# Graph attention over 128 batches: the loop over steps written out, loads of x on another queue, and another order at the end

**Trace summary.** One profiled execution on the slowest core, in us unless ns is written; L12 is line 12 of the kernel. 1 busy time (PEld: TensorE's weight loads), 2 busy tenths in 40 slices (PEclk: granted clock), 3 DMA queues, 4 the chain that ended last, 5 costly groups with the idle time before them and its releaser, 6 DMA issues.

```text
span 1805.9 us, 49764 instructions
## 1 busy us (share of the span) xinstructions
PE 1759.8 (97%) x14916; PEld 1417.8 (79%) x14916; DVE 1463.0 (81%) x5774; ACT 1301.1 (72%) x5348; POOL 925.3 (51%) x1028
## 2 busy tenths in 40 slices
PE   9999999999999999999999999999999999999997
PEld 8888877777777777777777777777777777777786
DVE  7889688878788787887878878787887878888776
ACT  6777577767777676776767777677777767777766
POOL 5666455555555454554545555555454555555322
PEclk9999999999999999999999999999999999999999
DMA  7666556666666665666656665666666666655443
GB/s 201 167 180 182 160 163 171 166 169 167 173 160 177 166 164 161 167 169 169 158 164 169 169 171 159 168 175 162 165 171 164 175 159 179 175 160 157 129 124 94
DMA packets 216253, 296.97 MB, mean 164 GB/s; under 512 B 57360, under 2 KB 78096, under 8 KB 215952
## 3 DMA queue, kind: packets, MB, share of 16 engines
q1 hardware_dynamic: 198096, 260.86, 52.2%
q10 hardware_dynamic: 17856, 32.51, 8.1%
HBM read 127.40 MB, written 33.68 MB: 89 GB/s over the span
## 4 chain that ended last, share of the span: by engine, by line
PE 90%; SPq 3%; issue 2%; DVE 2%; ACT 1%; DMA 1%; POOL 0%; ACTq 0%; DVEq 0%; POOLq 0%
PE bank_a L499 12%; PE bank_a L498 12%; PE bank_a L500 12%; PE quad L514 7%; PE bank_c L498 7%; PE bank_o L557 7%; PE bank_b L498 6%; PE bank_c L500 6%; PE bank_b L500 6%; PE bank_b L499 6%; PE bank_c L499 6%; SPq L419 3%; ACT pr L745 1%; DMA xs<-in_x 1%; DVE blocks L1002 0%
## 5 line engine op out<-in xcount | busy, mean ns | idle before, releaser
L1183 POOL TENSOR_TENSOR pr<-pr,inv_live 128x512 f32<-128x512 f32 x381 | 455.0, 1209 | 820.2 <-DVE inv_live L989 819.7
L745 ACT ACTIVATE pr<-a,negmax 128x128 f32<-128x128 f32 x2032 | 790.8, 396 | 29.4 <-issue 27.8
L1002 DVE STREAM_TRANSPOSE blocks<-pr 128x1024 f32<-128x1024 f32 x252 | 313.7, 1245 | 172.6 <-POOL pr L1183 94.6
L1019 DVE CUSTOM_DVE_ANT_0 a<-quad,adj 128x128 f32<-128x128 f32 x2032 | 444.4, 284 | 0.9 <-PE quad L514 0.8
L745 ACT ACTIVATION_READ_ACCUMULATOR pr<-a,negmax 128x1 f32 x2032 | 394.8, 194 | 0.0
L1028 DVE TENSOR_REDUCE absmax<-a 128x8 f32<-128x1024 f32 x254 | 309.1, 1217 | 0.0
L793 ACT CAST o_hi<-bank_o 128x512 fp32r<-128x512 f32 x126 | 74.0, 588 | 271.9 <-PE bank_o L557 271.5
L498 PE MATMUL bank_c<-w_hi_v,h_hi 128*128 128x512 f32 x512 | 214.6, 419 | 0.0
L498 PE MATMUL bank_a<-w_hi_o,o_hi 128*128 128x512 f32 x500 | 198.1, 396 | 7.2 <-ACT qk L761 5.9
L500 PE MATMUL bank_c<-w_hi_v,h_lo 128*128 128x512 f32 x512 | 203.3, 397 | 0.0
L499 PE MATMUL bank_c<-w_lo_v,h_hi 128*128 128x512 f32 x512 | 201.8, 394 | 0.0
(11 more groups left out here) (127 smaller groups left out, 3239.8 us busy)
## 6 DMA issues: line engine op xcount, KB each, us to landing
prT<-blocks SPq DMA_DIRECT2D x2016, 64.0 KB, 2.5
xs<-in_x SPq DMA_DIRECT2D x64, 512.0 KB, 6.0
xTs<-in_xT SPq DMA_DIRECT2D x62, 512.0 KB, 4.3
rows<-in_x ACTq DMA_DIRECT2D x124, 256.0 KB, 4.5
out<-rows SPq DMA_DIRECT2D x124, 256.0 KB, 4.9
spread<-row_stats SPq DMA_DIRECT2D x62, 256.0 KB, 4.7
adjs<-in_adj SPq DMA_DIRECT2D x64, 128.0 KB, 3.6
pr<-in_L_gnn_Wq SPq DMA_DIRECT2D x4, 256.0 KB, 5.4
```

Source lines behind the costliest of these rows:

```text
L745: last = nc.scalar.activation(probs_of(b)[:, i, :], scores_of(b)[:, i, :], ACT.Exp, bias=negmax[:, b.parity, i:i + 1], scale=-1.0, accum_o ...
L1002: nc.vector.transpose(blocks[b.parity][:, :, heads, :].rearrange("p j h q -> p h j q"), pr[:, heads, :].rearrange("p h (j m) -> p h j m", ...
L1019: last = nc.vector.tensor_tensor_reduce(out=scores_of(b)[:, i, :], in0=quad[r][:, c, :], in1=adj2[:, b.parity, :], scale=-SCALE, scalar=3. ...
L1183: nc.gpsimd.tensor_tensor(probs_of(b)[:, heads, :], probs_of(b)[:, heads, :], inv_live[:, b.parity, heads].unsqueeze(2).to_broadcast([P, K ...
```

**Old kernel.**

| | before |
|---|---|
| time, median of 3 runs | 1808.1 us (1807.34 to 1811.85) |
| profiled execution | time 1808.06 us, span 1805.9 us |
| mean granted TensorE clock | 0.996 |
| busy: TensorE / VectorE / ScalarE / GpSimd | 1759.8 / 1463.0 / 1301.1 / 925.3 us |
| instructions | 49764 |
| instruction DMA queues | 2.28 MB and 1.33 MB, 0.6% and 0.3% of the engines' span |
| DMA share | 52.2% on the queue of most transfers |

**Task.**

```python
h = jnp.maximum(_layernorm(x, axis=-1), 0.0)
q, k, v = split_heads(h @ Wq.T), split_heads(h @ Wk.T), split_heads(h @ Wv.T)
bias = (adj + adj)[:, None]
a = jnp.einsum('bhnd,bhmd->bhnm', q, k) * scale + bias
row_nonzero = jnp.any(a != 0, axis=-1, keepdims=True)
a = jnp.where(row_nonzero, a, -jnp.inf)
p = softmax(a, axis=-1)            # rows of NaN become 0
o = jnp.einsum('bhnm,bhmd->bhnd', p, v)
out = x + o.reshape(B, N, D) @ Wo.T
```

**Patch.** Every engine's steps are written out from the first to the last but the three of `finish`, so no step has a symbolic index. From step 0 on, ScalarE issues the loads of x at the head of its step (before, SyncE did); batch 10's load moves to ScalarE's preamble. A half unit that is alone in its step goes to `bank_b` and not to `bank_a`, and the output rows of that step then wait for `bank_a`'s last reader. In `finish`, SyncE issues 12 of the 16 moves of the third last batch and ScalarE the other four, and the copies of high and low parts of the third last batch's output come earlier in the order of ScalarE and VectorE.

```diff
-    first = {-4: 6, -2: 8, 0: 10, 1: 12, 3: 14, 4: 16, 5: 18, 7: 20}
+    first = {-4: 6, -2: 8, 1: 12, 3: 14, 4: 16, 5: 18, 7: 20}
...
-    FIRST, LAST = QUADS_FROM // BODY, B // BODY - 2
+    LAST_BY_SP = 3 * Q
...
-            return [(Batch(0, LATE + s), c, None, (bank_a, bank_b)[k], 2 * (LATE - 5 - 11) + done + k + 1)
-                    for k, (s, c) in enumerate(units.get(t.number, []))]
+            here = units.get(t.number, [])
+            banks = (bank_a, bank_b) if len(here) == 2 else (bank_b,)
+            return [(Batch(0, LATE + s), c, None, banks[k], 2 * (LATE - 5 - 11) + done + k + 1)
+                    for k, (s, c) in enumerate(here)]
...
         def steps(eng, step, finish, first=-8):
-            for n in range(first, BODY * FIRST):
-                step(Batch(0, n))
-            with eng.Fori(FIRST, LAST, 1) as g:
-                for s in range(BODY):
-                    step(Batch(g, s))
-            for n in range(BODY * LAST, B - FINISH):
+            for n in range(first, B - FINISH):
                 step(Batch(0, n))
             finish(*(Batch(0, n) for n in range(B - FINISH - 3, B)))
...
-            def move_blocks(t):
+            def move_blocks(t, moves=MOVES):
                 sp.wait_ge(blocks_turned, t.count(2, 2))
-                for i, j in MOVES:
+                for i, j in moves:
...
             def step(t):
+                if t.number < 0:
+                    for b in pairs_loaded(t):
+                        load_x(b)
...
                 if ramp:
-                    for b in pairs_loaded(t):
-                        load_x(b)
...
                 if not ramp:
-                    for b in pairs_loaded(t):
-                        if b.within(B):
-                            load_x(b)
...
             def finish(u2, u3, u4, t, u, v):
                 store(u2)
-                move_blocks(t)
+                move_blocks(t, MOVES[:LAST_BY_SP])
...
-                    elif n == 0:
+                    elif bank is bank_a:
                         pe.wait_ge(y_done, t.count(1, -2))
...
-                        pe.wait_ge(qk_saved, number - 2)
+                        pe.wait_ge(qk_saved, number - len(units))
...
-                    if units:
+                    if units and units[0][3] is bank_b:
+                        pe.wait_ge(y_done, t.count(1, -2))
+                    elif units:
                         pe.wait_ge(qk_saved, units[0][-1])
...
+            def load_x(b):
+                act.wait_ge(stats_done, (b - 3).count(1, 1))
+                act.dma_start(xs[:, b.slots, :], x_of[b.group, :, b.pair, :]).then_inc(x_in[b.pair_place], 16)
...
             def step(t):
+                for b in pairs_loaded(t):
+                    if b.within(B):
+                        load_x(b)
                 if t.within(B):
                     exponentials(t, (3,))
...
+            def move_last_blocks(t):
+                act.wait_ge(blocks_turned, t.count(2, 2))
+                for i, j in MOVES[LAST_BY_SP:]:
+                    act.dma_start(prT[t.parity][BLK * j:BLK * j + BLK, i, :, :],
+                                  blocks[t.parity][BLK * i:BLK * i + BLK, j, :, :]
+                                  ).then_inc(blocks_moved[t.parity], 16)
...
                 exponentials(u, (2, 3))
+                move_last_blocks(t)
                 normalise_last(u)
                 exponentials(v, (0,))
                 save_pT(u, 0)
+                high_oT(t)
                 exponentials(v, (1, 2))
-                high_oT(t)
                 save_pT(u, 2)
...
+            load_x(b0 + 10)
             exponentials(b0, (0, 1))
...
                 save_pT(u, 1)
+                low_oT(t)
+                save_pT(u, 3)
                 reciprocals(v, 0)
                 live_rows_only(v, 0)
-                low_oT(t)
-                save_pT(u, 3)
                 row_absmax(v, 1)
```

More of the change, by code:

```diff
@@ L377, in load_x @@
                 if (b - 3).within(B):
[L378 to L381, removed]
+                    sp.wait_ge(h_normed if b.number < 2 * SLOTS else stats_done, (b - 3).count(1, 1))
                 sp.dma_start(xs[:, b.slots, :], x_of[b.group, :, b.pair, :]).then_inc(x_in[b.pair_place], 16)
```

**After the run.** New time over old: 0.9755, so faster.

The kernel after takes 1767.64 us (median of 4 runs, 1762.64 to 1769.06) against 1809.97 us (1807.34 to 1817.47, 4 runs): ratio 0.9755, 95% interval 0.9719 to 0.9791, 42.3 us less. The profiled execution took 1767.77 us (span 1766.0 us), that of before 1808.06 us: 40.3 us lie between the two traces, and they can be placed.

A forecast was written before the change was run, and what follows sets the result against it. The prediction took TensorE to bound the kernel. Its terms, 25.3 (loop) + 3 (half units) + 1.5 (moves at the end), made about 30 us of 1808, so 1778 us, range 1769 to 1792.

The forecast's parts named there:

- TensorE bounds the kernel: Written-out steps from 200 to 300 us: TensorE busy for all 100.00 us, all other engines with slack.
- the idle time which the profile puts down to "issue": In the loop, TensorE waits 15.8 us in 11 times ahead of the scores, 9.5 us in 8 ahead of the transposed output.
- written-out steps run without it: Writing the loop's steps out removes the waits for issue, since steps already written out show no such loss.
- the stretch from 200 to 300 us: Taken as already written out, with TensorE busy for all 100.00 us; the ground for putting the rival low.
- I put all 25.3 us down to the loop's jump: TensorE's issue waits in the loop: eleven back edges of twelve iterations cause them all; writing out gains 25.3 us.
- I count 3 us: Lone half units in the second bank remove most of the output rows' waits, 5.9 us in 4 times; 3 us counted.
- I count 0: Loads of x by ScalarE cost an engine that is not the limit and relieve SyncE; gain counted 0.
- I count 1.5: Tail, third last batch: four of sixteen moves on ScalarE's queue save about 2.5 us there, 1.5 us counted.
- The rival named ahead: Longer instruction stream reaches TensorE late: 1.44 us in every third of 96 steps, 46 us, 1824 us; put low, slower 0.03.

**Why the direction was right and the size too small.**

**Main cause.** TensorE's own back edge, the jump from the end of the loop's body to its beginning. With the steps written out and nothing else changed, the kernel went from 1823.1 to 1777.1 us on one chip, 46.0 of the 58.5 us that the whole change brings there. With the loop put back on TensorE alone it took 1793.4 us; with the loop put back on the four other engines and not on TensorE it took 1765.1 us, no more than the 1764.6 to 1767.6 us of the change as it is. At most edges TensorE stands still twice. Its instruction queue moves 21 more packets for eleven edges, and each of the stops, 61 in three traces, ended 1.2 to 2.0 us after a packet of instructions had landed: TensorE waits for its instructions.

**Right.** The forecast said that TensorE bounds the kernel, that the idle time which the profile puts down to "issue" (a wait for nothing that it shows) is the loop's jump, and that written-out steps run without it. All hold: the undisturbed step is 13.52 us before and after, and TensorE is busy for 1280 of 1280 us in the middle. One reading behind it was off: of the stretch from 200 to 300 us, called written out, only the part up to 262 us is; the rest is the first iteration of the loop, which has no back edge ahead of it. The conclusion stands, as TensorE is busy for all of it.

**The step that failed: "I put all 25.3 us down to the loop's jump" took the idle time in the profile's list of waits for the time lost.** The steps of the same trace were 34.85 us longer over the eleven edges. Two things were missing in the 25.3. The profile draws the last matmul before a stop as longer than it holds TensorE up, and so each stop is given 0.2 to 0.25 us less than it costs; at one edge the drawing accounts for 0.33 of 0.47 us. With the loop put back on all engines, 25.2 us of waits in 22 stops stood for 30.3 us of longer steps. And three of the eleven edges in the kernel before were followed by a stretch with a granted clock near half: these edges cost 4.4 us on average and the other eight 2.7, so about 5 us came back as slower matmuls that count as busy. The 34.85 are 25.3 shown, 5.2 for the three edges at the lower clock (3 times 4.43 - 2.70) and 4.3 left, 0.23 for each of the 19 stops.

**"I count 3 us" for the half units was too small.** Half units that are alone in their step now have a second bank, so the output rows no longer wait for the copy of a unit. This brings 6.94 us by the traces of the kernel before and after, and 6.93 by those of the kernel with only the steps written out and the kernel after: 1.73 us in each of four steps, where the list of waits showed 1.48. The forecast took 3 of the 5.9 us shown, with no row behind the halving; all 5.9 us of waits were lost time, and some more.

**"I count 0" for the loads of x, issued by ScalarE and not SyncE, was too small at the start.** The steps in the middle bear the 0 out, since the step is 13.52 us with either queue. At the start the kernel after is 2.1 us ahead in the first of these pairs of traces and 4.6 us in the second, where SyncE's queue had the loads of x behind the moves and they ended in the chain of waits. In the second pair nothing else of the change acts there, but no run moved these loads alone, and the kernel with only the steps written out has a stretch at the lower clock there too.

**"I count 1.5" for the moves at the end is not settled.** In the first pair of traces the end, from the scores of batch 126, is 3.96 us longer after the change (42.94 against 38.99 us), in the second 1.5 us shorter (40.43 against 41.92). In the three traces of the kernel after with a loop put back, whose end is the same, it took 40.2 to 40.4 us, so the 42.94 are the exception. They are seen in the stretches of the kernel after (length, busy PE, PEld, DVE, ACT, POOL; clock; DMA; GB/s):

```profile
1724.00:1731.00 7.00, 4.22 (x52) 3.00 (x46) 6.73 (x33) 2.52 (x9) 1.47 (x3) 0.98 0.42 109
1731.00:1738.00 7.00, 6.15 (x43) 4.95 (x44) 3.96 (x11) 6.26 (x29) 2.04 (x2) 0.53 0.48 127
```

TensorE's wait for the moves that the term was about, those of the third last batch, went from 2.0 us to none in the first pair and from 0.9 to 0.8 us in the second. A longer one came ahead of it. The shorter last steps reach the transposed output of batch 124, the fourth last, before SyncE has issued its sixteen moves; TensorE waits 3.6 us for them and then runs at a clock of 0.53. The wait alone is no exception, as the other four traces have 2.8 to 3.3 us of it; but their mean clock from the scores of batch 126 on is 0.95 or 0.96, and here it is 0.88. With four of these moves on ScalarE's queue TensorE no longer waited for them (0.7 us are left, for VectorE), but at 1764.2 us the kernel can't be told from a second measurement of the change as it is, 1764.6 us.

**The rival named ahead, instructions reaching TensorE late in the longer program, did not come.** TensorE's queue of instructions moved less when written out, 1.93 MB against 2.28 MB. It was the loop in which instructions came late.

**What stays open.** The kernel before took 1810 us on one chip and 1820 and 1823 us on two others, the kernel after 1767.6 us on the first and 1764.6 us on the last. A lower mean clock on those chips (0.989 to 0.997, against 0.996 in the profiled execution) can't be all of it: one run of it there had 0.997 and still took 1817.2 us, against 1808.1 us in the profiled execution. The kernel before has no trace from there. The price of an edge, 2.4 us when TensorE alone loops and 2.8 us when all engines do, goes with how early the first fetch starts: 2.1 to 2.9 us before TensorE runs out of work in the one, 1.3 to 2.6 us in the other, and at most 0.7 us before at the three edges of the kernel before that have a stretch at the lower clock behind them (and at one more). Why it starts later there is not shown.

**What to carry to other kernels.**

Measure what a loop costs by the distance between the starts of one instruction that comes once in each step, at the edge and away from it, and not by the idle time that a list of waits shows: the last instruction before a stop hides a part of it, and the lower clock behind it counts as busy time. Where one engine is never idle within the body, its own back edge is what counts. Here, with that engine written out, the back edges of the engines with slack cost nothing that could be measured (1765.1 us with them, 1764.6 to 1767.6 us without), so leaving those engines in the loop lost nothing; with that engine in the loop as well, they added 8 us (1801.6 against 1793.4).

**What the runs showed of the hardware.**

A back edge of TensorE with a body of eight steps cost mostly two stops, together 2.3 to 2.8 us on average in three traces, and 3.8 to 4.9 us at the four edges with a granted clock near half behind them. Each stop ended 1.2 to 2.0 us after a packet of 16 KB had landed on TensorE's instruction queue, 2.2 to 3.5 us after the packet's start. The second stop comes after the same 18 of 32 matmuls at every edge that has one, in the kernel before and in the two kernels with TensorE in a loop put back, timeline of the one with TensorE alone in it:

```profile
370.05 0.84 PE L559 MATMUL bank_o<-prT,vs 128*32 128x128 f32 x18
372.19 0.64 PE L559 MATMUL bank_o<-prT,vs 128*32 128x128 f32 x14 [1.29 <-issue]
```

Written out, with 14916 matmuls and as many weight loads in one stream, TensorE showed no such stop, though packets of instructions came every 12 to 22 us.
